# A fake-quantised linear layer behind attention: two exact products per weight group move from VectorE to ScalarE, in another order of blocks

**Profiler page.** One profiled execution on the slowest core, in us unless ns is written; L12 is line 12 of the kernel. 1 busy time (PEld: TensorE's weight loads), 2 busy tenths in 40 slices (PEclk: granted clock), 3 DMA queues, 4 the chain that ended last, 5 costly groups with the idle time before them and its releaser, 6 DMA issues.

```text
span 352.7 us, 6236 instructions; the slowest of 8 cores (349.3 to 352.7 us)
## 1 busy us (share of the span) xinstructions
PE 326.5 (93%) x2128; PEld 221.2 (63%) x2128; DVE 265.4 (75%) x789; ACT 188.2 (53%) x475; POOL 79.4 (23%) x114
## 2 busy tenths in 40 slices
PE   0599998999999999999999999999999999999992
PEld 0467756645635765765855445477378888888881
DVE  2429799998999898889999949398148957754184
ACT  3426300497894777786787979853553532221000
POOL 0000050030150120930372608730120013220000
PEclk9999999999899699999999999999999999999998
DMA  6999791506165544286482482514041463200022
GB/s 144 310 335 256 220 171 20 180 2 93 60 90 137 166 72 112 72 168 187 92 129 90 137 142 59 155 54 137 15 180 59 167 193 115 63 3 0 0 121 119
DMA packets 16696, 42.55 MB, mean 121 GB/s; under 512 B 3940, under 2 KB 4324, under 8 KB 16664
## 3 DMA queue, kind: packets, MB, share of 16 engines
q1 hardware_dynamic: 16328, 41.74, 44.9%
q0 software_dynamic: 336, 0.41, 1.0%
HBM read 29.32 MB, written 6.35 MB: 101 GB/s over the span
## 4 chain that ended last, share of the span: by engine, by line
PE 72%; issue 10%; DVE 6%; DMA 6%; ACT 4%; SPq 1%; DVEq 0%
PE ps L836 13%; PE ps L780 12%; PE ps L692 10%; PE ps L749 9%; PE ps L762 8%; PE ps L765 8%; PE ps L724 5%; PE ps L678 3%; DMA probs<-x_own 2%; DVE unused L1028 2%; ACT probs L875 2%; DMA qs<-xo 2%; PE ps L813 2%; DMA w_raw<-wq 2%; DVE mx L1028 1%
## 5 line engine op out<-in xcount | busy, mean ns | idle before, releaser
L1028 DVE CUSTOM_DVE_ANT_0 unused<-ps,distance 128x256 bf16<-128x256 f32 (+2 forms) x192 | 104.1, 597 | 11.1 <-PE ps L724 10.4
L875 ACT ACTIVATE probs<-ps 128x512 f32<-128x512 f32 (+7 forms) x256 | 91.0, 419 | 28.6 <-PE ps L749 24.9
L749 PE MATMUL ps<-qs,ks 116*128 116x512 f32 (+4 forms) x176 | 73.5, 429 | 3.4 <-ACT probs L875 2.3
L724 PE MATMUL ps<-ks,qs 96*128 96x256 f32 (+2 forms) x192 | 71.4, 394 | 2.2 <-DVE mxf L1028 0.8
L692 PE MATMUL ps<-xw,wqs 128*128 128x512 f32 x192 | 52.5, 409 | 12.8 <-DVE xw L1003 12.8
L749 PEld LDWEIGHTS ps<-qs,ks 116*128 116x128 f32 x176 | 34.0, 196 | 33.9 <-ACT probs L875 28.8
L692 PEld LDWEIGHTS ps<-xw,wqs 128*128 128x128 f32 x192 | 37.4, 199 | 19.7 <-DVE xw L1003 12.8
L724 PEld LDWEIGHTS ps<-ks,qs 96*128 96x128 f32 x192 | 37.8, 200 | 15.3 <-DVE mx L1028 6.0
L1251 POOL TENSOR_SCALAR_AFFINE_SELECT probs<-probs 128x256 f32<-128x256 f32 x64 | 26.8, 429 | 90.4 <-ACT probs L875 89.9
L762 PE MATMUL ps<-probs,v 128*32 128x64 f32 (+7 forms) x512 | 43.3, 409 | 0.1
L765 PE MATMUL ps<-probs,ones 128*32 128x64 f32 (+7 forms) x512 | 42.4, 406 | 0.0
(11 more groups left out here) (122 smaller groups left out, 405.1 us busy)
## 6 DMA issues: line engine op xcount, KB each, us to landing
wst<-wf SPq DMA_DIRECT2D x13, 512.0 KB, 6.4
qs<-xo SPq DMA_DIRECT2D x18, 256.0 KB, 5.6
w_raw<-wq SPq DMA_DIRECT2D x8, 512.0 KB, 5.9
wf_d<-wst SPq DMA_DIRECT2D x8, 512.0 KB, 5.4
w_raw<-wo SPq DMA_DIRECT2D x8, 512.0 KB, 4.2
w_raw<-wf_d SPq DMA_DIRECT2D x8, 512.0 KB, 3.9
probs<-x_own SPq DMA_DIRECT2D x4, 512.0 KB, 10.2
probs<-x_other SPq DMA_DIRECT2D x4, 512.0 KB, 14.5
```

The costliest lines, as they stand in the source:

```text
L724: nc.tensor.matmul(mx_ps[use_of(g, m) % MXB][:, 0:keys], qs[0:3 * D, g % 2, h, q * P:(q + 1) * P], ks[0:3 * D, k0:k0 + keys], start=True, ...
L749: nc.tensor.matmul(o, ks[0:KR, n * P:(n + 1) * P], qs[0:KR, t % 2, h:h + heads, STEP * n:TQ], start=True, stop=True).then_inc(sc_done, 1)
L875: nc.scalar.activation(prob(n)[:, h, :], sc_ps[(t * SC + i) % SCB][:, at_col:at_col + N], ACT.Exp, scale=SLOPE[t * HPG + h]).then_inc(exp_ ...
L1028: nc.vector.tensor_tensor_reduce(out=unused[:, m % 2, 0:keys], in0=mx_ps[use % MXB][:, 0:keys], in1=distance[:, d0:d0 + keys], scale=1.0, ...
```

**Old kernel.**

| | before |
|---|---|
| median of 3 runs | 353.37 us (352.41 to 354.44) |
| the profiled execution's own time | 354.4 us |
| span of its slowest core | 352.7 us (cores 349.3 to 352.7) |
| busy: TensorE products, VectorE, ScalarE, GpSimd | 326.5, 265.4, 188.2, 79.4 us |
| chain that ended last, by engine | PE 72%, issue 10%, DVE 6%, DMA 6%, ACT 4% |
| mean granted TensorE clock, slowest core | 0.981 of full speed |

**Reference program.**

```python
def layer(x, Wqkv, Wo, weight, bias):        # x: (4, 1024, 1024) float32
    x = layernorm(x + attention(x, Wqkv, Wo))   # 32 query heads, one key/value head of 32, ALiBi, causal
    return layernorm(x + einsum('bsd,od->bso', x, quantize_dequantize(weight)) + bias)

def quantize_dequantize(w):                  # w: (1024, 1024), groups of 128 along the last dim
    wg = w.reshape(1024, 8, 128)
    scale = max(abs(wg), axis=-1, keepdims=True) / 7.0
    safe = where(scale > 0, scale, 1.0)
    return (clip(round(wg / safe), -8.0, 7.0) * scale).reshape(1024, 1024)
```

**Change tried.** ScalarE makes the two products -n hi and -n lo, each group of 128 columns with its own factor: the first into the remainder's buffer, the second into the weight tile, which has been read by then. VectorE only adds, 512 columns at a time: the weight tile to the first product, then the second product to that. The third step stays as it was, group by group, and so do clip and the product with the scale. A weight tile is handed back to its loader after both sums instead of after the first. All begins and stretches in the table of orders are new, and the wait for the identity matrix is now also ahead of the first turn of the maxima.

```diff
 TIMES = {
     "SP": {
-        "load_wkv": {None: (-24.290521, 0.559196)},
...
+        "load_wkv": {None: (-14.156151, 0.996465)},
...
@@ load_w
                 elif n >= KT:
-                    sp.wait_ge(left_done, 2 * HV * (n - KT) + HV)
+                    sp.wait_ge(left_done, 2 * HV * (n - KT + 1))
@@ TensorE
             def turn_maxima(g):
+                if g == 0:
+                    pe.wait_ge(ident_in, 16)
@@ ScalarE
+            def high_product(u, j):
+                if j == 0 and u >= 2:
+                    act.wait_ge(wf_out[u % 2], 16 * (u // 2))
+                act.wait_ge(near_done, KT * u + j + 1)
+                cols = slice(j * P, (j + 1) * P)
+                nc.scalar.activation(res[u % 2][:, cols], near[u % 2][:, cols], ACT.Copy, scale=minus_hi[:, u * KT + j:u * KT + j + 1]).then_inc(high_done, 1)
+
+            def low_product(u, j):
+                if j % GH == 0:
+                    act.wait_ge(left_done, u * 2 * HV + j // GH + 1)
+                cols = slice(j * P, (j + 1) * P)
+                nc.scalar.activation(w_tile[(u + FIRST) % WB][:, cols], near[u % 2][:, cols], ACT.Copy,
+                                     scale=minus_lo[:, u * KT + j:u * KT + j + 1]).then_inc(low_done, 1)
...
+                items += [(t_quant(u, 0.82 + 0.20 * j / KT), high_product, u, j) for j in range(KT)]
+                items += [(t_quant(u, 1.15 + 0.20 * j / KT), low_product, u, j) for j in range(KT)]
@@ VectorE
-            def exact_step(u, i, j):
-                w, n, r = grouped(w_tile[(u + FIRST) % WB]), grouped(near[u % 2][:, :]), grouped(res[u % 2])
-                half = j // GH
...
-                a, b, c = ((n, minus_hi, w), (n, minus_lo, r), (r, inv, n))[i]
-                at = u * KT + j
-                to = n if i == 2 else r
-                ins = nc.vector.scalar_tensor_tensor(out=to[:, j, :], in0=a[:, j, :], scalar=b[:, at:at + 1], in1=c[:, j, :], op0=ALU.mult, op1=ALU.add)
+            def left_step(u, i, half):
+                dve.wait_ge((high_done, low_done)[i], KT * u + (half + 1) * GH)
+                w, r = (a[:, half * CH:(half + 1) * CH] for a in (w_tile[(u + FIRST) % WB], res[u % 2]))
+                nc.vector.tensor_tensor(r, r, w, ALU.add).then_inc(left_done, 1)
+
+            def quotient_step(u, j):
+                n, r = grouped(near[u % 2][:, :]), grouped(res[u % 2])
+                half = j // GH
                 if j % GH == 0:
...
+                    dve.wait_ge(left_done, (u * 2 + 1) * HV + half + 1)
+                at = u * KT + j
+                ins = nc.vector.scalar_tensor_tensor(out=n[:, j, :], in0=r[:, j, :], scalar=inv[:, at:at + 1], in1=n[:, j, :], op0=ALU.mult, op1=ALU.add)
...
-                items += [(t_quant(u, 1.0 + 0.72 * (i * KT + j) / (3 * KT)), exact_step, u, i, j) for i in range(3) for j in range(KT)]
+                items += [(t_quant(u, 1.08 + 0.3 * i + 0.1 * half), left_step, u, i, half) for i in range(2) for half in range(HV)]
+                items += [(t_quant(u, 1.56 + 0.14 * j / KT), quotient_step, u, j) for j in range(KT)]
```

More of the change, by code:

```diff
@@ L189 @@
+        "load_qscale": {None: (-5.958741, 0.024184)},
+        "load_ident": {None: (7.349459, 0.972823)},
+        "load_distance": {None: (7.178013, 0.188856)},
+        "load_own": {0: (-14.886223, 0.035018), 1: (-10.530557, 1.191146), 2: (-9.412762, 5.00372), 3: (-7.904337, 6.351148)},
+        "load_other": {0: (-3.192806, 1.094644), 1: (-1.027322, 0.322433), 2: (2.713439, 0.045898), 3: (4.127956, 1.048978)},
         "load_wq": {
-            0: (-24.341837, 0.214037), 1: (-2.568794, 0.321913), 2: (7.272257, 0.328293), 3: (17.249925, 0.029865),
@@ L217 @@
-            4: (127.991335, 0.022064), 5: (136.91129, 0.042976), 6: (147.514529, 6.328853),
+            0: (32.467727, 0.216747), 1: (36.767894, 3.66409), 2: (42.605748, 0.189957), 3: (52.553194, 4.362578),
+            4: (69.878347, 2.132931), 5: (75.09877, 1.853669), 6: (83.413806, 8),
         },
         "put_reciprocals": {
-            0: (56.068536, 0.095834), 1: (91.137065, 2.275038), 2: (103.144772, 0.744171), 3: (112.531213, 0.040254),
-            4: (132.384052, 0.35642), 5: (137.219796, 0.829913), 6: (148.409859, 0.14239),
+            0: (36.063844, 2.428315), 1: (40.13247, 0.900732), 2: (48.983417, 0.230266), 3: (67.441903, 0.02),
@@ L222 @@
+            4: (72.9343, 0.347756), 5: (77.072842, 0.049357), 6: (87.828847, 0.066017),
         },
         "get_reciprocals": {
-            0: (82.683824, 1.344152), 1: (93.705028, 0.315705), 2: (104.657482, 1.295377), 3: (135.980116, 0.792767),
-            4: (137.213969, 0.71754), 5: (141.653079, 0.210752), 6: (150.97582, 0.02),
-        },
-        "load_bias": {None: (168.660966, 0.079675)},
-        "load_rows": {0: (155.668745, 0.542526), 1: (156.025763, 0.649544), 2: (156.081687, 1.251578), 3: (161.86355, 0.048818)},
+            0: (36.949319, 1.085272), 1: (47.196337, 4.710524), 2: (57.676426, 1.335804), 3: (70.856487, 0.066733),
@@ L229 @@
+            4: (76.307695, 0.02), 5: (78.529109, 0.076916), 6: (89.63849, 7.330138),
+        },
+        "load_bias": {None: (91.462774, 2.95308)},
+        "load_rows": {0: (94.460113, 1.654135), 1: (97.647118, 6.013107), 2: (105.890661, 0.367247), 3: (110.508573, 0.079318)},
         "load_back": {
-            0: (147.388381, 0.030809), 1: (149.535718, 0.136567), 2: (158.425632, 6.640543), 3: (159.734021, 1.537215),
-            4: (167.714059, 0.020831), 5: (173.562977, 3.782065), 6: (174.174975, 1.545206), 7: (174.360981, 0.240313),
+            0: (95.709607, 0.021801), 1: (104.100865, 0.656841), 2: (106.162505, 1.549502), 3: (108.94086, 0.058457),
+            4: (114.606228, 0.113764), 5: (122.445601, 0.085716), 6: (123.180691, 0.399089), 7: (124.541204, 0.781507),
@@ L257 @@
-        "turn_values": {None: (4.257038, 0.041692)},
-        "attended_first": {0: (91.27868, 0.169831), 1: (91.384856, 1.897042), 2: (91.474366, 6.16091), 3: (92.625932, 0.044954)},
+            0: (15.484529, 0.964008), 1: (20.668243, 0.215603), 2: (33.558143, 0.031493), 3: (45.307948, 0.132389),
+            4: (52.475948, 0.574099), 5: (63.302055, 0.382353), 6: (72.351677, 0.601778), 7: (73.765821, 0.659684),
+        },
+        "turn_values": {None: (14.674136, 0.258661)},
+        "attended_first": {0: (73.123704, 0.099145), 1: (73.335564, 0.283037), 2: (73.471357, 6.134816), 3: (75.30264, 6.830535)},
@@ L265 @@
-            4: (122.247246, 0.053706), 5: (132.019432, 0.436069), 6: (136.024756, 0.270964), 7: (139.608527, 0.032541),
+            0: (87.025859, 0.034432), 1: (90.517067, 1.167219), 2: (96.98854, 2.010226), 3: (102.891711, 1.825522),
+            4: (107.274704, 2.0099), 5: (109.533932, 3.189148), 6: (114.432072, 0.052151), 7: (120.313556, 0.301158),
         },
-        "turn_rows": {0: (111.361214, 3.742167), 1: (122.189524, 0.02), 2: (128.144221, 0.377589), 3: (135.235314, 0.076707)},
+        "turn_rows": {0: (95.442442, 0.529721), 1: (100.975164, 0.192476), 2: (107.503597, 0.417956), 3: (112.539064, 0.028639)},
@@ L273 @@
     "ACT": {
-        "wkv_high": {None: (-0.344806, 6.702756)},
+        "wkv_high": {None: (-2.767577, 0.284209)},
         "wq_high": {
-            0: (-8.036568, 0.335294), 1: (1.711942, 0.854183), 2: (3.068501, 0.302438), 3: (6.873739, 4.269145),
-            4: (11.420663, 1.043131), 5: (18.493432, 1.335521), 6: (38.451836, 4.010175), 7: (46.063774, 0.041721),
+            0: (-3.280053, 3.060883), 1: (-0.547754, 1.775503), 2: (0.863993, 0.022482), 3: (3.133256, 0.700574), 4: (15.17901, 8),
+            5: (16.495649, 0.034036), 6: (34.17574, 2.011936), 7: (53.63202, 6.90427),
@@ L285 @@
+            4: (18.73215, 0.078963), 5: (56.010049, 0.063209), 6: (67.406973, 8), 7: (77.854472, 0.139731),
+        },
+        "x_high": {0: (-0.842877, 0.071787), 1: (2.018891, 1.267807)},
+        "keys_high": {0: (7.662343, 0.028528), 1: (8.579652, 0.271438)},
         "exps": {
-            0: (20.408702, 0.05056), 1: (26.859145, 0.288854), 2: (36.760813, 0.141448), 3: (53.696058, 0.04778),
-            4: (68.682645, 0.244514), 5: (77.825245, 1.650142), 6: (90.495931, 1.030323), 7: (100.347724, 3.370614),
+            0: (18.291819, 0.539226), 1: (32.528583, 0.586036), 2: (41.726455, 1.442398), 3: (58.216317, 0.361295),
+            4: (74.522852, 0.711825), 5: (82.254956, 0.352923), 6: (96.020453, 0.163447), 7: (105.947438, 0.957532),
@@ L295 @@
-            5: (83.655784, 0.782957), 6: (101.085605, 1.290248),
+            0: (28.540218, 2.590895), 1: (41.945932, 0.22454), 2: (57.541461, 0.858321), 3: (72.167972, 0.04257),
+            4: (82.240007, 0.089414), 5: (85.789213, 0.093792), 6: (105.839782, 2.845059),
         },
         "wo_high": {
-            0: (57.842292, 0.049869), 1: (72.852315, 0.177135), 2: (77.903772, 0.162614), 3: (78.32076, 0.027227),
-            4: (80.889881, 4.370558), 5: (88.635352, 8), 6: (91.731608, 0.915909), 7: (100.836638, 1.512691),
```

(83 more changed lines are left out.)

117 lines of the change are left out of this document (47 added, 70 removed), and 16 rows, old and new, of the table TIMES.

**Effect.** The kernel now needs 2.4% more time.

The kernel with the change takes 362.1 us, the median of four runs (361.55 to 364.55), against 352.9 us of the kernel before on the same chip: a ratio of 1.0238 with a 95% interval of 1.0183 to 1.0294. It is slower by 2.4%, and by at least 1.8%. In the profiled execution the cores' spans went from 349.3 to 352.7 us up to 354.4 to 362.8 us; the mean of the eight spans rose from 351.2 to 357.9 us.

What follows compares the result with a forecast made beforehand. TensorE was taken to set the end, fed from fixed-order lists on VectorE and ScalarE. A gain of 3 to 6 us, less 1 to 3 us on ScalarE, summed to about 3 us less: 350 us, range 343 to 358.5.

Steps and rivals of the forecast that it cites:

- The lighter VectorE releases pieces sooner: Early stretches of the quantisation, VectorE at 28.5 of 30 us: pieces for TensorE released sooner, a gain of 3 to 6 us.
- VectorE sheds 17 us, ScalarE gains 39.6 us and gets nearly full: Quantisation between attention groups: 39.2 us leave VectorE, 22 us come; ScalarE's load rises from 23 to some 28 of 30 us.
- ScalarE takes back 1 to 3 us by delaying exponentials: From 180 us on, exponentials stand behind products on ScalarE, which takes back 1 to 3 us of the gain.
- The forecast's way to a slower kernel: Last six groups: full ScalarE delays exponentials about 1 us each, VectorE's relief brings nothing: about 359 us; chance of slower 0.32.
- The start and the tail stay within about a microsecond: Start and tail, where TensorE works through projections and the linear layer: change within a microsecond or so.
- What the sum left out: Whole kernel: the sum of early gain, ScalarE's take-back and unchanged start and tail was about 3 us less.

Runs made afterwards that it cites:

- light kernel: The kernel before, in its own order, with the first two exact steps cut to 8 columns of one group per half block: 353.44 us, ratio 0.9985.

**Why the prediction was wrong.**

The forecast was 350 us, faster by 3; the kernel took 362.1 us, slower by 9. The main cause is the new order of blocks on the engines, which the forecast priced at nothing. With the moved arithmetic cut to a few columns in both, so that neither engine has much of it to do, the kernel took 353.4 us in the old order and 359.9 us in the new: 6.4 us for the order, of which up to about 1 us may be the hand-overs between VectorE and ScalarE that the new one keeps. The old arithmetic in the new order, with no such hand-over, took 367.0 us, 12.7 us more than the kernel before beside it. What is left of the loss, 2 to 3 us, is the new arithmetic within the new order; the intervals of 1.0150 (1.0109 to 1.0190) and 1.0238 (1.0183 to 1.0294) just touch, so its size is only roughly known.

- *The lighter VectorE releases pieces sooner, worth 3 to 6 us in the early stretches.* This step failed. VectorE did get lighter (28.5 to 26.0 us of the 30 us from 60 us on), but TensorE fell from 28.1 to 26.5 us. In the old order, with nearly all of the first two exact steps taken off VectorE, the kernel took 353.4 us against 354.0 us, a ratio of 0.9985 (0.9954 to 1.0016). A VectorE at 95% in a stretch looked like a limit and was none. The trace of the kernel before already bounded the gain: from 60 to 150 us its slowest core's TensorE was idle for 3.1 us in all, and in front of the pieces it waited for VectorE's maxima 0.8 us over the whole run, in five waits of at most 0.2 us:

```profile
PE ps L724 <- DVE mxf L1028: 0.8, 5, 0.2
```

- *VectorE sheds 17 us, ScalarE gains 39.6 us and gets nearly full.* Nearly right. The products took 40.3 us busy, and from 90 us on ScalarE reached 25 to 29 us of 30. The sums took 23.8 us, not 22, at 752 ns each where the one sum of that size before had shown 693, so VectorE shed 15.4 us by its groups. The engines' total busy times moved less, VectorE's by 11.6 us down and ScalarE's by 32.3 us up.
- *ScalarE takes back 1 to 3 us by delaying exponentials.* Too small to tell. With its products cut to small ones the kernel took 361.1 us in place of 362.1, with intervals that overlap. The forecast's way to a slower kernel, 359 us by crowded exponentials, lies near the measured time but isn't what made it.
- *The start and the tail stay within about a microsecond.* The tail did: with the new order from the output projection on alone, the light kernel took 353.6 us. The start didn't: against a light kernel in the old order up to the first scores of group 1, the new order throughout cost 3.0 us more in the mean over the cores, the hand-overs included. One place in it is seen in the trace: TensorE waits 1.3 to 1.4 us on every core for VectorE's copy of the values, which the new list puts behind other steps, and around that wait, from 75 to 90 us, seven of the eight cores lose 1.7 to 3.5 us to a lower granted clock, where the kernel before lost at most 1.0. Groups 4 to 7 in the new order cost 2.7 us more.
- *What the sum left out.* This step failed too, and it is the larger failure: the sum added the prices of work and took the order around it as given, though every list was new. In the lists, an item that comes early waits at the head, with all that follows. With the old three-step arithmetic in the new order the kernel took 367.0 us; with 4.9 us of ScalarE's work moved behind the next group's exponentials it took 366.7 us, since VectorE then waited 3.8 us for that work ahead of the next maxima; and with the new arithmetic put by hand into the old lists it took 393.4 us. The kernel with the new arithmetic thus takes 362 or 393 us, by where its items stand.

The loss reaches TensorE as two things that can be counted: its idle time, a mean of 10.8 us over the cores against 6.8 before, and time lost to a lower granted clock, 4.7 us against 2.5. Together they are 6.2 of the 6.7 us by which the mean span grew. The slowest core grew by more, 10.1 us, and lost more of both: 13.4 us idle and 8.5 us by the clock, against 6.4 and 5.1 us on the slowest core before.

What stays open: which items of the new lists make the 2.7 us in groups 4 to 7, where TensorE's idle time grows by less than 1 us; how much of the start's loss would go if VectorE's copy of the values alone were moved; and whether the new arithmetic would gain in an order made well for it on this chip.

**What to carry to other kernels.**

Where every engine runs a fixed list and waits at its head, a new order is a change of its own: time it with the arithmetic taken out, in both orders, before crediting or blaming the arithmetic. A busy share near full is no price for relief; first read how long the engine that sets the end waits for the one to be relieved (0.8 us here), then take the work away altogether in the old order, and if the time stands still, don't move it. When a wait needs several conditions, check in the code which of them ended last; the engine that a row names may have been done long before. A move of work to another engine also moves its waits, and a buffer's wait in front of the wrong queue can cost more than the work.

**What the hardware showed that was not expected.**

A short wait of TensorE was followed here by a stretch at half clock that cost more than the wait. TensorE's windows of the kernel after, core 2 (length, busy, clock, DMA):

```profile
85.00:90.00 5.00, 5.00 (x99) 1.00 0.95 240
90.00:95.00 5.00, 3.07 (x9) 0.82 0.02 2
95.00:100.00 5.00, 5.00 (x16) 0.50 0.00 0
100.00:105.00 5.00, 4.82 (x20) 1.00 0.19 77
```

From 90 to 95 us TensorE was busy for 3.1 of 5 us, and from 95 to 100 us it ran at a granted clock of 0.50, the 1.2 GHz level, while busy throughout. The idle time was 1.9 us; the clock took 3.4 us (0.9 and 2.5, each 5 us times one minus the clock). That agrees with the Trainium skill, "TensorE: Matmul & The Clock Gate" (What's actually happening), by which the clock has these two levels and follows how busy the engine has been. Cores of one execution differ in it: over the span the clock was 0.972 on this core and 0.987 on two others that ran the same lists and ended about 8 us sooner.
